# A fused adapter, attention and Sinkhorn kernel: the order of its front phase, one stage deeper

## The chip, the cores and the metric

The kernel runs on one core of one Trainium2 chip. The metric is the time on the device in microseconds (us), from the start of the program to its end; lower is better. Five engines work side by side, each through its own list of instructions in order: TensorE (PE in the profile, with its weight loads as PEld), VectorE (DVE), ScalarE (ACT), GpSimd (POOL) and SyncE (SP, which only issues transfers). They meet at semaphores: an instruction that waits holds up all that stand behind it on its engine.

## The reference, cut to what matters

The input x has 128 samples of 64 tokens and 1024 channels, in float32. Each sample picks one adapter of 8 and one of 64, both of rank 16.

```
h = adapter1(x)                      # (x B1^T) A1^T, rank 16
s = (h*q)(h*k)^T * scale per head    # 4 heads of 256
x = x + (causal sigmoid(4 s)) (h*v)
g = adapter2(x)                      # rank 16
l = rmsnorm(g) W^T + base            # 24 logits per sample and token
H = sinkhorn(l[0:16] / 0.1, 50 row and column rounds)   # 4 x 4 per token
x = x + mix of g's four streams by H + branch(g) spread by a softmax
```

The 50 Sinkhorn rounds are serial: each row sum needs the column factors just made, and each column sum the row factors.

## The kernel before

All work on a pair of samples is done on tiles of 128 partitions (two samples of 64 tokens). The 64 pairs form 16 groups of four. The program is laid out in 32 **slots**. Slots 0 to 15 are the front phase: slot b finishes group b (attention and logits) and starts group b+1. Slots 16 to 31 are the back phase: slot 16+g adds the two results of group g to x and stores it.

The Sinkhorn rounds of 16 pairs (four groups) form a **chain**; there are four, numbered 0 to 3. A chain has 106 **ticks**. An ordinary tick is one half round: DVE multiplies the 4 x 4 matrices by the last factors (`k_weigh`, L1067), DVE sums them (`k_add`, L1074), ACT takes the logarithm (`k_log`, L773) and then an exponential with scale -1, which gives the reciprocal (`k_recip`, L777). The next tick needs that result, so one chain alone runs back and forth between DVE and ACT. Some ticks do other things (normalising the logits, maxima, the switch between halves, the final matrices).

The ticks are spread over the slots by a formula. Each front slot has 12 **tick points** (`A_PTS`), each back slot 8; at point k every chain c runs the ticks that fall due by then:

```
return min(NTICK, max(0, int(RATE * (slot - 4 * c - 4 + part / pts))))
```

What falls due at one point is run in `rounds`: a round holds at most one tick of each chain, and DVE does all its multiplications first and then all its sums. DVE and ACT have the same points; the front's own operations stand between the points in an order written out by hand, one list in the body of each engine.

The operations of group b in the front are, in the order in which they depend on one another:

- `xb(b, 0)`, `xb(b, 1)` (PE, L498, 128 small matmuls; they need the adapter tiles bt and the input xt from DMA), `split` (DVE, L986 and L991), `turn` and `query` (PE, L508, L515), `turned` and `query` (ACT, L727, L732; both together are `front_tail`), `score` (PE, L530);
- `magnitude`, `power`, `logarithm` (ACT, L738, L745, L751, two of each), `minus` (DVE, L997, two), `weight` (ACT, L757, two), `mask` (POOL L1284 and DVE L1007, a half each);
- `attend` (PE, L545), `diag_o` (DVE, L1013), `keep_o` (ACT, L763), `cross` (PE, L555 and L558), `u2` (DVE, L1023 and L1025);
- `turn2` (PE, L565), `turned2` (ACT, L768), `logit` (PE, L571), `logits` (DVE, L1031 to L1039).

Beside these, sixteen `branch` products (PE, L477, eight long matmul halves of 128x256 each) build a table for the back phase; ACT copies each out of PSUM bank 3 (L719). `BRANCH` puts one into each of slots 4 to 7, two into each of slots 8 to 13 and none elsewhere. A second branch product waits until ACT has copied the first.

The factors of a chain pass through PSUM (form `ps<-zone`) where `uv_bank` names a bank, and through SBUF where it says None.

Of the kernel before, what the change touches and what calls it, by code (L numbers as in the profile page):

```python
# [47 lines left out]
NCHAIN = NPAIR // CP  # L48
HALF = 50
NTICK = 2 * HALF + 6  # L50
RATE = 9.64
A_PTS, C_PTS = 12, 8
PACKED = 8

# [8 lines left out]
def rounds(slot, k, pts):  # L63

    def due(c, part):
        return min(NTICK, max(0, int(RATE * (slot - 4 * c - 4 + part / pts))))

    todo = [(c, due(c, k), due(c, k + 1)) for c in range(NCHAIN)]
    for r in range(max(n1 - n0 for _, n0, n1 in todo)):
        yield [(c, n0 + r) for c, n0, n1 in todo if n0 + r < n1]  # L70


def uv_bank(slot, c):
    if slot < NGRP:
        return (1, 6, 7, None)[c]
    if c == 3 and slot < 20:
        return None
    return (None, 2, 3, 2)[c]


def uv_places():
# [25 lines left out]
def program(nc, io):  # L107
    with ExitStack() as ctx:
# [294 lines left out]
        def _(pe):  # L403
# [106 lines left out]
            def query(g):  # L510
                u, body = g % 2, g // 2
                pe.wait_ge(cp_ok[u], body + 1)
                pe.wait_ge(bdm_ok[u], body + 1)
                for h in range(H):
                    mm = pe.matmul(ps[:, 0, h * T:(h + 1) * T], mbd[:, u, h, :],  # L515
                                   btc[:, u, P:P + T], start=True, stop=True)
                mm.then_inc(q_mm[u], 1)
# [62 lines left out]
            for b in range(NGRP):  # L580
                f = b + 1
                more = f < NGRP
                if more:
                    xb(f, 0)
                    xb(f, 1)
                if b == 0:
                    l_table()
                if BRANCH[b]:
                    branch(doubles(b))
                if more:  # L590
                    turn(f)
                    query(f)
                attend(b)
                if more:
                    score(f)
                cross(b)
                if BRANCH[b] == 2:
                    branch(doubles(b) + 1)
                turn2(b)
                logit(b)  # L600


            def turn_u(g, k):
# [48 lines left out]
            def last_weighed():  # L652
                for c, bank in BORROWED:
                    pe.wait_ge(k_w[c], weighed(last_in(c, bank) + 1))
            for k in range(2):
                turn_u(0, k)
            last_weighed()
            for g in range(NGRP):
                for half in range(2):
# [6 lines left out]
        def _(act):  # L666
# [173 lines left out]
            gate_exp()  # L840
            for b in range(NGRP):
                more = b + 1 < NGRP
                magnitude(b, 0)
                magnitude(b, 1)
                ticks(b, 0, A_PTS)
                power(b, 0)
                ticks(b, 1, A_PTS)
                logarithm(b, 0)
                power(b, 1)
                ticks(b, 2, A_PTS)  # L850
                logarithm(b, 1)
                ticks(b, 3, A_PTS)
                if b == 0:
                    l_table()
                if BRANCH[b]:
                    branch(doubles(b))
                ticks(b, 4, A_PTS)
                weight(b, 0)
                ticks(b, 5, A_PTS)
                weight(b, 1)  # L860
                ticks(b, 6, A_PTS)
                if more:
                    front_tail(b + 1)
                ticks(b, 7, A_PTS)
                keep_o(b)
                ticks(b, 8, A_PTS)
                if BRANCH[b] == 2:
                    branch(doubles(b) + 1)
                ticks(b, 9, A_PTS)
                turned2(b)  # L870
                ticks(b, 10, A_PTS)
                ticks(b, 11, A_PTS)


            def turned_u(g, j):
# [19 lines left out]
        def _(dve):  # L895
# [297 lines left out]

            split(0)
            for b in range(NGRP):
                ticks(b, 0, A_PTS)
                ticks(b, 1, A_PTS)
                minus(b, 0)
                ticks(b, 2, A_PTS)
                ticks(b, 3, A_PTS)  # L1200
                minus(b, 1)
                ticks(b, 4, A_PTS)
                if b + 1 < NGRP:
                    split(b + 1)
                ticks(b, 5, A_PTS)
                ticks(b, 6, A_PTS)
                mask(b)
                ticks(b, 7, A_PTS)
                if b == 0:
                    gates()  # L1210
                diag_o(b)
                ticks(b, 8, A_PTS)
                ticks(b, 9, A_PTS)
                u2(b)
                ticks(b, 10, A_PTS)
                logits(b)
                ticks(b, 11, A_PTS)


            def add(g, half, j):  # L1220
# [7 lines left out]
            for g in range(NGRP):  # L1228
                for k in range(C_PTS):
                    if g == 0 and k == 0:  # L1230

                        ticks(NGRP, 0, C_PTS)
                    add(g, k // 4, k % 4)
                    if g or k:
                        ticks(NGRP + g, k, C_PTS)
# [3 lines left out]
        def _(pool):  # L1239
# [55 lines left out]
            for b in range(NGRP):  # L1295
                u, body = b % 2, b // 2
                if b == 0:
# [8 lines left out]
                    fetch(lg_g, tab_lg, 1, 2, l_in)  # L1306
                    spread_l(0)
                else:
                    spread_c(b)
                    spread_l(b)  # L1310
                    if b + 1 < NGRP:
                        spread_m(b + 1)
                    mask(b)
                if b + 3 < NGRP:
                    pool.wait_ge(bdm_ok[1 - u], (b + 1) // 2 + 1)
# [111 lines left out]
```

## Time and profile before

| | |
|---|---|
| time, median of 3 runs | 753.52 us (753.46 to 754.29) |
| the profiled execution, its own time | 760.06 us |
| its span, first to last instruction | 758.3 us |
| busy: PE, PEld, DVE, ACT, POOL | 534.6, 372.3, 484.4, 326.7, 200.9 us |
| mean granted TensorE clock | 0.762 |

The profiled execution is some 6.5 us longer than the median of the unprofiled ones. Busy times are sums over a span in which the stages have different limits, so the share of one engine over the whole span says little; the rows below go by stage. A stage here runs from one group's `u2` to another's: `u2` of groups 0, 3, 7, 11, 13 and 15 starts at 95.8, 137.6, 216.6, 324.5, 391.2 and 444.7 us. The first addition of the back phase starts at 457.4 us, and that of group 7 (slot 23) at 626.2 us.

### The profile page before, as it was taken

How to read it: one execution, taken by the hardware profiler on the slowest of the kernel's cores; microseconds unless marked ns; L12 is line 12 of the kernel's file. 1: busy time of each engine (PE TensorE's matmuls, PEld its weight loads, DVE VectorE, ACT ScalarE, POOL GpSimd, SP SyncE). 2: the span in 40 equal slices, each digit the busy share in tenths (PEclk: the TensorE clock that was granted, in tenths of full speed). 3: DMA queues.
4: the chain of work that ended last, by engine and by line, in shares of the span. 5: the costliest groups of instructions: out<-in, count | busy, mean ns of one | idle time of the engine just before them, and what ended most of it. 6: DMA issues, size and time to landing. Idle time of an engine off the chain costs nothing.

```text
span 758.3 us, 15023 instructions
## 1 busy us (share of the span) xinstructions
PE 534.6 (71%) x5260; PEld 372.3 (49%) x5260; DVE 484.4 (64%) x1218; ACT 326.7 (43%) x1120; POOL 200.9 (26%) x212
## 2 busy tenths in 40 slices
PE   4386578777885576675464257668678679989996
PEld 3375457655654454454443134334344346656653
DVE  5101223565656856858779867999998998984342
ACT  0023144445544645645647553555445444441110
POOL 0110264223333213303021053122232224444430
PEclk9688567866666875665756559667889788999999
DMA  7987527855651534533426301546768689999997
GB/s 281 363 317 243 187 60 239 284 190 193 208 166 38 172 116 150 183 120 128 128 93 232 121 29 56 203 175 223 267 206 298 241 285 323 376 370 405 408 401 288
DMA packets 92046, 166.19 MB, mean 219 GB/s; under 512 B 12405, under 2 KB 62338, under 8 KB 90882
## 3 DMA queue, kind: packets, MB, share of 16 engines
q1 hardware_dynamic: 86850, 146.70, 55.4%
q0 software_dynamic: 3840, 9.77, 4.0%
q10 hardware_dynamic: 1280, 8.75, 2.9%
q8 instruction: 42, 0.69, 0.4%
q14 instruction: 34, 0.28, 0.1%
HBM read 124.62 MB, written 44.76 MB: 223 GB/s over the span
## 4 chain that ended last, share of the span: by engine, by line
issue 30%; DVE 27%; PE 16%; POOL 9%; ACT 6%; DMA 6%; SPq 5%; DVEq 0%; POOLq 0%; ACTq 0%
DVE zone L1067 11%; DVE zone L1074 7%; DVE xt L1226 6%; PE ps L632 5%; DMA cbuf<-tab_t 3%; PE ps L640 3%; ACT zone L773 2%; ACT ps L777 2%; PE ps L437 2%; POOL mbd L1253 2%; POOL m_g L1244 2%; POOL lg_g L1244 2%; POOL c_g L1244 2%; SPq L361 1%; SPq L300 1%
## 5 line engine op out<-in xcount | busy, mean ns | idle before, releaser
L773 ACT ACTIVATE zone<-zone 128x64 f32<-128x64 f32 x396 | 98.8, 250 | 188.0 <-DVE zone L1074 187.5
L632 PE MATMUL ps<-cbuf 128*64 128x256 f32 x1024 | 144.9, 428 | 49.5 <-ACT cbuf L883 21.2
L1067 DVE TENSOR_TENSOR zone<-zone,ps 128x256 f32<-128x256 f32 x353 | 139.7, 416 | 58.5 <-ACT ps L777 57.2
L1074 DVE TENSOR_REDUCE zone<-zone 128x64 f32<-128x256 f32 x388 | 148.4, 413 | 4.0
L632 PEld LDWEIGHTS ps<-cbuf 128*64 128x64 f32 x1024 | 75.7, 151 | 105.2 <-issue 52.6
L1226 DVE TENSOR_TENSOR xt<-xt,ps 128x512 f32<-128x512 f32 x128 | 85.2, 679 | 51.4 <-PE ps L640 44.0
L1343 POOL TENSOR_TENSOR ubuf<-d_all,u_all 128x512 f32<-128x512 f32 x64 | 66.6, 1065 | 111.9 <-PE ps L610 90.5
L1284 POOL TENSOR_TENSOR prob<-prob,con 128x512 f32<-128x512 f32 x16 | 20.4, 1274 | 285.2 <-ACT prob L757 285.2
L498 PE MATMUL ps<-xt,bt 128*32 128x128 f32 x2048 | 84.7, 342 | 15.4 <-issue 15.4
L498 PEld LDWEIGHTS ps<-xt,bt 128*32 128x32 f32 x2048 | 77.6, 156 | 23.0 <-issue 20.2
L777 ACT ACTIVATE ps<-zone 128x64 f32<-128x64 f32 x357 | 81.2, 228 | 11.2
L640 PE MATMUL ps<-av,obd 32*128 32x256 f32 x512 | 78.0, 425 | 0.0
L640 PEld LDWEIGHTS ps<-av,obd 32*128 32x128 f32 x512 | 46.8, 197 | 31.9 <-issue 27.9
L883 ACT ACTIVATE cbuf<-ps 128x512 f32<-128x512 f32 x64 | 36.5, 585 | 51.2 <-PE ps L610 51.2
L997 DVE SCALAR_TENSOR_TENSOR prob<-ps,soft 128x512 f32<-128x512 f32 x32 | 21.9, 688 | 44.1 <-ACT soft L751 43.9
L545 PE MATMUL ps<-prob,bn 128*32 128x256 f32 x128 | 16.0, 585 | 43.0 <-issue 22.2
L508 PE MATMUL ps<-con,btc 128*128 128x128 f32 x16 | 6.5, 407 | 51.9 <-DVE xb L986 51.9
L477 PE MATMUL ps<-ubuf,cbuf 128*128 128x256 f32 x128 | 41.9, 484 | 0.0
L610 PE MATMUL ps<-con,ubuf 128*128 128x128 f32 x256 | 39.6, 303 | 2.2 <-POOL ubuf L1343 2.2
L1330 POOL TENSOR_TENSOR obd<-o_all,con 128x512 f32<-128x512 f32 x16 | 16.6, 1039 | 82.7 <-PE ps L640 74.9
L610 PEld LDWEIGHTS ps<-con,ubuf 128*128 128x128 f32 x256 | 30.7, 153 | 14.4 <-issue 13.2
L555 PEld LDWEIGHTS ps<-cbd,obd 128*128 128x128 f32 x128 | 26.1, 302 | 16.8 <-DVE obd L1013 9.0
(128 smaller groups left out, 636.3 us busy)
## 6 DMA issues: line engine op xcount, KB each, us to landing
xt<-in_x SPq DMA_DIRECT2D x32, 1024.0 KB, 7.4
xt<-in_xrow SPq DMA_DIRECT2D x32, 1024.0 KB, 8.0
out<-xt SPq DMA_DIRECT2D x32, 1024.0 KB, 6.6
bt<-in_bx SPq DMA_DIRECT2D x256, 64.0 KB
cbuf<-tab_t SPq DMA_DIRECT2D x128, 128.0 KB, 3.8
zone<-in_b2g ACTq DMA_DIRECT2D x2, 2048.0 KB, 10.2
cbuf<-in_a2c ACTq DMA_DIRECT2D x4, 1024.0 KB, 10.6
tab_t<-av SPq DMA_DIRECT2D x8, 512.0 KB
```

Source lines behind the costliest of these rows:

```text
L477: mm = pe.matmul(ps[:, 3, (j - j0) * HD:(j - j0 + 1) * HD], a2_tab[:, c * D + g * P:c * D + (g + 1) * P], wbr[:, k * HD:(k + 1) * HD], sta ...
L498: mm = pe.matmul(ps[32 * j:32 * j + 32, 0, w * P:(w + 1) * P], bt[:, u, w, 32 * j:32 * j + 32, c], xt[:, u, j, c * P:(c + 1) * P], start=( ...
L610: mm = pe.transpose(ps[:, j % 2, h * P:(h + 1) * P], ubuf[:, j % 2, h * P:(h + 1) * P], ident)
L632: pe.matmul(ps[64 * q:64 * q + 64, 4 + j, h * HD:(h + 1) * HD], ut[:, u, j, n * P + 64 * q:n * P + 64 * q + 64], t2[:, u, 2 * j + q, :], s ...
L640: mm = pe.matmul(ps[:, 4 + j, h * HD:(h + 1) * HD], obd[rows, u, n * P:(n + 1) * P], av[rows, u, n * HD:(n + 1) * HD], start=False, stop=T ...
L773: act.activation((lrow if row else lcol)[c], small[c], ACT.Ln).then_inc(k_ln[c], 1)
L777: act.activation(uv_at(c, n), (lrow if row else lcol)[c], ACT.Exp, scale=-1.0).then_inc(k_uv[c], 1)
L1067: dve.tensor_tensor(t4(c), (kr if row else kc)[c] .rearrange("p (t i j) -> p t i j", i=4, j=4), bc(uv_at(c, n - 1).rearrange("p (t j) -> p ...
L1074: dve.tensor_reduce(s4(c), t4(c), AX, ALU.add).then_inc(k_sum[c], 1)
L1226: dve.tensor_tensor(v, v, ps[:, 4 + j, :], ALU.add).then_inc(f_ok[j], 1)
L1244: pool.indirect_dma_start(dst[:, g % 2, :], None, tab, bass.IndirectOffsetOnAxis(idx[:, g, k:k + 1], 0)).then_inc(done[g % 2], 16)
L1343: pool.tensor_tensor(ubuf[:, b, :].rearrange("p (k r j) -> p k r j", r=R, j=H), bc(d_all[:, pair, :].rearrange("p (k j) -> p k j", j=H), 2 ...
```

## The change

Nothing is computed differently. Four things are moved.

- **The logits of a group move into the next slot.** PE runs `turn2(b-1)` at the start of slot b, ahead of `xb`, and `logit(b-1)` behind `xb`; ACT's `turned2(b-1)` and DVE's `logits(b-1)` follow. Those of group 15 are done at the start of slot 16.
- **The second branch product** stands ahead of `attend` instead of behind `cross`; ACT copies it out near the end of the slot. In slots 4 to 7, with one branch product, ACT's copy moves to the same end of the slot.
- **The hand-written orders** of ACT and DVE leave a tick point between an operation and the one it reads; DVE's `split` now comes ahead of both `minus`, and `u2` is DVE's last work of a slot.
- **The schedule of the ticks**: a chain begins half a slot later (`LAG` 4.5 instead of 4) and runs at 10.1 ticks a slot instead of 9.64. Chain 2's factors go through SBUF in slot 16, and the banks of the back phase change places.

```
-RATE = 9.64
+RATE = 10.1
+LAG = 4.5
...
-        return min(NTICK, max(0, int(RATE * (slot - 4 * c - 4 + part / pts))))
+        return min(NTICK, max(0, int(RATE * (slot - 4 * c - LAG + part / pts))))
...
-    if c == 3 and slot < 20:
+    if c == 3 and slot < 20 or c == 2 and slot == NGRP:
         return None
-    return (None, 2, 3, 2)[c]
+    return (None, 3, 2, 3)[c]
...
                 f = b + 1
                 more = f < NGRP
+                if b:
+                    turn2(b - 1)
                 if more:
                     xb(f, 0)
                     xb(f, 1)
-                if b == 0:
+                if b:
+                    logit(b - 1)
+                else:
                     l_table()
                 if BRANCH[b]:
                     branch(doubles(b))
                 if more:
                     turn(f)
                     query(f)
+                if BRANCH[b] == 2:
+                    branch(doubles(b) + 1)
                 attend(b)
                 if more:
                     score(f)
                 cross(b)
-                if BRANCH[b] == 2:
-                    branch(doubles(b) + 1)
-                turn2(b)
-                logit(b)
+            turn2(NGRP - 1)
...
-            for k in range(2):
-                turn_u(0, k)
+            turn_u(0, 0)
+            logit(NGRP - 1)
+            turn_u(0, 1)
...
+                ticks(b, 0, A_PTS)
                 magnitude(b, 0)
+                ticks(b, 1, A_PTS)
+                if b:
+                    turned2(b - 1)
                 magnitude(b, 1)
-                ticks(b, 0, A_PTS)
+                ticks(b, 2, A_PTS)
                 power(b, 0)
-                ticks(b, 1, A_PTS)
+                ticks(b, 3, A_PTS)
+                power(b, 1)
+                ticks(b, 4, A_PTS)
                 logarithm(b, 0)
-                power(b, 1)
-                ticks(b, 2, A_PTS)
+                ticks(b, 5, A_PTS)
                 logarithm(b, 1)
-                ticks(b, 3, A_PTS)
...
-                if BRANCH[b]:
+                if BRANCH[b] == 2:
                     branch(doubles(b))
-                ticks(b, 4, A_PTS)
+                ticks(b, 6, A_PTS)
                 weight(b, 0)
-                ticks(b, 5, A_PTS)
+                ticks(b, 7, A_PTS)
                 weight(b, 1)
-                ticks(b, 6, A_PTS)
+                ticks(b, 8, A_PTS)
                 if more:
                     front_tail(b + 1)
-                ticks(b, 7, A_PTS)
+                ticks(b, 9, A_PTS)
                 keep_o(b)
-                ticks(b, 8, A_PTS)
+                if BRANCH[b] == 1:
+                    branch(doubles(b))
+                ticks(b, 10, A_PTS)
                 if BRANCH[b] == 2:
                     branch(doubles(b) + 1)
-                ticks(b, 9, A_PTS)
-                turned2(b)
-                ticks(b, 10, A_PTS)
                 ticks(b, 11, A_PTS)
+            turned2(NGRP - 1)
...
             for b in range(NGRP):
-                ticks(b, 0, A_PTS)
-                ticks(b, 1, A_PTS)
-                minus(b, 0)
-                ticks(b, 2, A_PTS)
-                ticks(b, 3, A_PTS)
-                minus(b, 1)
-                ticks(b, 4, A_PTS)
+                for n in range(4):
+                    ticks(b, n, A_PTS)
                 if b + 1 < NGRP:
                     split(b + 1)
+                ticks(b, 4, A_PTS)
+                if b:
+                    logits(b - 1)
                 ticks(b, 5, A_PTS)
+                minus(b, 0)
                 ticks(b, 6, A_PTS)
-                mask(b)
+                minus(b, 1)
                 ticks(b, 7, A_PTS)
                 if b == 0:
                     gates()
+                ticks(b, 8, A_PTS)
+                mask(b)
+                ticks(b, 9, A_PTS)
                 diag_o(b)
-                ticks(b, 8, A_PTS)
-                ticks(b, 9, A_PTS)
+                ticks(b, 10, A_PTS)
+                ticks(b, 11, A_PTS)
                 u2(b)
-                ticks(b, 10, A_PTS)
-                logits(b)
-                ticks(b, 11, A_PTS)
...
                         ticks(NGRP, 0, C_PTS)
+                        logits(NGRP - 1)
```

GpSimd's list changes in one place only: `spread_m(b + 1)` now stands ahead of `spread_c(b)` and `spread_l(b)`.

The compiled order shows it at three places. First, PE in a slot with two branch products, before. A slot begins with the 64 matmuls of 32x128 of one row (`xb`); the rows `ps<-ubuf,cbuf` are the branch products, `ps<-prob,bn` is `attend`, `ps<-cbd,obd` and `ps<-con,xb` are `cross`, `ps<-con,bn` is `turn2` and `ps<-lbd,b2t` is `logit`.

```order
L498 MATMUL ps<-xt,bt 32x128 x64
L477 MATMUL ps<-ubuf,cbuf 128x256 x4
L508 MATMUL ps<-con,btc 128x128
L515 MATMUL ps<-btc,mbd 128x64 x4
L545 MATMUL ps<-prob,bn 32x256 x4
L530 MATMUL ps<-qt,btc 128x256 x4
L555 MATMUL ps<-cbd,obd 128x64 x4
L558 MATMUL ps<-con,xb 128x64
L477 MATMUL ps<-ubuf,cbuf 128x256 x4
L565 MATMUL ps<-con,bn 128x128
L571 MATMUL ps<-lbd,b2t 128x160
```

The same stretch of PE in the changed kernel, where the line numbers of `xb`, `branch` and `attend` are one higher:

```order
L499 MATMUL ps<-xt,bt 32x128 x64
L572 MATMUL ps<-lbd,b2t 128x160
L478 MATMUL ps<-ubuf,cbuf 128x256 x4
L509 MATMUL ps<-con,btc 128x128
L516 MATMUL ps<-btc,mbd 128x64 x4
L478 MATMUL ps<-ubuf,cbuf 128x256 x4
L546 MATMUL ps<-prob,bn 32x256 x4
L531 MATMUL ps<-qt,btc 128x256 x4
L556 MATMUL ps<-cbd,obd 128x64 x4
L559 MATMUL ps<-con,xb 128x64
```

The second branch product went from behind `cross` to ahead of `attend`, and `turn2` and `logit`, which closed the slot, now stand in the next one; `logit` is behind the 64 matmuls of `xb`.

Second, ACT from `keep_o` (`o_all<-ps`) in slot 9, before. The pairs of `zone<-zone` and `ps<-zone` of 128x64 are the logarithm and the exponential of one chain's tick (two rows `zone<-zone` of 128x256 are the switch between a chain's halves); `av<-ps` copies out the second branch product and `b2t<-ps` is `turned2`.

```order
L763 ACTIVATE o_all<-ps 128x256
L773 ACTIVATE zone<-zone 128x64
L777 ACTIVATE ps<-zone 128x64
L719 ACTIVATE av<-ps 128x512
L773 ACTIVATE zone<-zone 128x64
L777 ACTIVATE ps<-zone 128x64
L773 ACTIVATE zone<-zone 128x64
L777 ACTIVATE ps<-zone 128x64
L768 ACTIVATE b2t<-ps 128x128
```

The same place in the changed kernel:

```order
L768 ACTIVATE o_all<-ps 128x256
L787 ACTIVATE zone<-zone 128x256
L788 ACTIVATE zone<-zone 128x256
L778 ACTIVATE zone<-zone 128x64
L782 ACTIVATE ps<-zone 128x64
L724 ACTIVATE av<-ps 128x512
L778 ACTIVATE zone<-zone 128x64
L782 ACTIVATE ps<-zone 128x64
L778 ACTIVATE zone<-zone 128x64
L782 ACTIVATE ps<-zone 128x64
L778 ACTIVATE zone<-zone 128x64
L782 ACTIVATE ps<-zone 128x64
```

The copy of the second branch product still stands one tick point behind `keep_o`, but `turned2` no longer follows it, and PE makes what it copies ahead of `attend` now.

Third, DVE from `u2` (`bn<-ps,con`, `u_all<-ps`) in a slot with one chain, before; a row `zone<-zone,ps` and a row `zone<-zone` are a tick, the three rows from `lg_all<-ps` on are `logits`, and `prob<-ps,soft` is the first `minus`.

```order
L1023 TENSOR_TENSOR bn<-ps,con 128x128
L1025 COPY u_all<-ps 128x64
L1067 TENSOR_TENSOR zone<-zone,ps 128x256
L1074 TENSOR_REDUCE zone<-zone 128x64
L1031 COPY lg_all<-ps 128x96
L1036 TENSOR_TENSOR gy<-ps,u_all 128x64
L1039 TENSOR_REDUCE ms_all<-gy 128x4
L1067 TENSOR_TENSOR zone<-zone,ps 128x256
L1074 TENSOR_REDUCE zone<-zone 128x64
L1067 TENSOR_TENSOR zone<-zone,ps 128x256
L1074 TENSOR_REDUCE zone<-zone 128x64
L997 SCALAR_TENSOR_TENSOR prob<-ps,soft 128x512
```

The same place in the changed kernel, where `btc<-ps,con`, `xb<-ps,con` and `btc<-btc` are `split` of the group after next:

```order
L1032 TENSOR_TENSOR bn<-ps,con 128x128
L1034 COPY u_all<-ps 128x64
L1076 TENSOR_TENSOR zone<-zone,ps 128x256
L1083 TENSOR_REDUCE zone<-zone 128x64
L1076 TENSOR_TENSOR zone<-zone,ps 128x256
L1083 TENSOR_REDUCE zone<-zone 128x64
L1076 TENSOR_TENSOR zone<-zone,ps 128x256
L1083 TENSOR_REDUCE zone<-zone 128x64
L995 TENSOR_TENSOR btc<-ps,con 128x128
L995 TENSOR_TENSOR xb<-ps,con 128x128
L1000 TENSOR_TENSOR btc<-btc 128x64
L1076 TENSOR_TENSOR zone<-zone,ps 128x256
```

Before, `logits` came one tick after `u2`, and `split` behind both `minus` (outside these rows). Now three ticks stand between `u2` and `split`, and `logits` follows after one more.

## Rows read from the trace of the kernel before

**Rows 1.** Windows: us; busy of PE, PEld, DVE, ACT, POOL; clock, DMA share, GB/s.

```profile
95.80:137.60 41.80, 33.25 (x498) 26.79 (x498) 12.85 (x37) 17.00 (x36) 24.47 (x28) 0.74 0.54 180
137.60:216.60 79.00, 60.26 (x696) 46.33 (x696) 47.17 (x125) 41.34 (x124) 25.16 (x28) 0.68 0.61 199
216.60:324.50 107.90, 71.82 (x721) 53.76 (x722) 73.65 (x203) 58.45 (x202) 25.29 (x28) 0.69 0.44 144
324.50:391.20 66.70, 38.16 (x365) 29.12 (x365) 49.95 (x141) 36.55 (x135) 12.20 (x13) 0.63 0.37 118
391.20:444.70 53.50, 21.92 (x195) 16.34 (x194) 42.70 (x122) 32.64 (x123) 3.52 (x4) 0.60 0.37 128
457.40:626.20 168.80, 123.78 (x792) 72.73 (x794) 156.33 (x384) 84.75 (x336) 41.46 (x40) 0.81 0.62 218
```

**Rows 2.** Waits of DVE, 137.6 to 444.7 us: total us, times, longest.

```profile
DVE zone L1067 <- ACT ps L777: 46.6, 51, 4.2
DVE prob L997 <- ACT soft L751: 16.9, 13, 1.8
DVE bn L1023 <- PE ps L558: 14.6, 11, 3.2
DVE lg_all L1031 <- PE ps L571: 7.8, 7, 1.9
DVE obd L1013 <- PE ps L545: 3.3, 8, 0.5
```

**Rows 3.** Waits of ACT in the same stretch.

```profile
ACT av L719 <- PE ps L477: 36.7, 8, 6.7
```

**Rows 4.** Timeline, slots 9 and 13, round a second branch product: start, duration.

```profile
270.36 3.73 PE L477 MATMUL ps<-ubuf,cbuf 128*128 128x256 f32 x8
...
274.18 0.60 ACT L719 ACTIVATE av<-ps 128x512 f32<-128x512 f32 x1 [6.73 <-PE ps L477]
...
275.22 0.85 DVE L1067 TENSOR_TENSOR zone<-zone,ps 128x256 f32<-128x256 f32 x2 [4.19 <-ACT ps L777]
...
395.60 0.42 DVE L1067 TENSOR_TENSOR zone<-zone,ps 128x256 f32<-128x256 f32 x1 [3.99 <-ACT ps L777]
```

**Rows 5.** Timeline of DVE in slot 6, with one chain.

```profile
186.73 0.42 DVE L1067 TENSOR_TENSOR zone<-zone,ps 128x256 f32<-128x256 f32 x1 [0.58 <-ACT ps L777]
...
187.52 0.68 DVE L997 SCALAR_TENSOR_TENSOR prob<-ps,soft 128x512 f32<-128x512 f32 x1
...
188.19 0.42 DVE L1067 TENSOR_TENSOR zone<-zone,ps 128x256 f32<-128x256 f32 x1
```

**Rows 6.** Timeline of slot 1, which has no ticks.

```profile
99.40 5.93 PE L498 MATMUL ps<-xt,bt 128*32 128x128 f32 x128
...
100.78 1.23 ACT L757 ACTIVATE prob<-prob 128x512 f32<-128x512 f32 x2 [0.33 <-DVE prob L997]
...
105.94 0.68 DVE L1007 TENSOR_TENSOR prob<-prob,con 128x512 f32<-128x512 f32 x1
...
107.11 0.64 PE L545 MATMUL ps<-prob,bn 128*32 128x256 f32 x8
...
109.17 1.08 PE L555 MATMUL ps<-cbd,obd 128*128 128x64 f32 x8 [0.77 <-issue]
...
110.50 0.29 DVE L1023 TENSOR_TENSOR bn<-ps,con 128x128 f32<-128x128 f32 x1 [1.91 <-PE ps L558]
...
111.07 0.44 PE L565 MATMUL ps<-con,bn 128*128 128x128 f32 x1 [0.60 <-DVE u_all L1025]
```

**Rows 7.** Timeline of PE within `xb` of group 10.

```profile
254.31 1.22 PE L498 MATMUL ps<-xt,bt 128*32 128x128 f32 x17 [3.89 <-issue]
```

**Rows 8.** Groups by line on DVE: count, busy us, mean ns, idle before.

```profile
L1074 DVE TENSOR_REDUCE zone<-zone 128x64 f32<-128x256 f32 x388 | 148.4, 413 | 4.0
L1067 DVE TENSOR_TENSOR zone<-zone,ps 128x256 f32<-128x256 f32 x353 | 139.7, 416 | 58.5 <-ACT ps L777 57.2
L1067 DVE TENSOR_TENSOR zone<-zone 128x256 f32<-128x256 f32 x35 | 21.0, 600 | 3.9 <-ACT zone L777 3.9
```

More of the change, by code:

```diff
@@ L1308, in _ @@
                 else:
+                    if b + 1 < NGRP:
+                        spread_m(b + 1)
                     spread_c(b)
                     spread_l(b)
-                    if b + 1 < NGRP:
-                        spread_m(b + 1)
                     mask(b)
```

## Prediction

> **What bounds the kernel now.** I first read the windows by stage [rows 1]. Slots 1 to 3 have no ticks: 41.8 us in which DVE is busy 12.9. In slots 4 to 7 (one chain) DVE is busy 47.2 of 79.0 us, in slots 8 to 11 (two) 73.7 of 107.9, in 12 and 13 (three) 50.0 of 66.7, in 14 and 15 42.7 of 53.5. PE is not the limit in slots 8 to 15 either, and the DMA share is 0.37 to 0.44. So the front waits in turns, engine for engine. In the back phase to slot 22 DVE is busy 156.3 of 168.8 us: that part is bound by DVE's own work. From slot 23 on the change moves only the dates of some ticks.
>
> Then I read what DVE waits for between 137.6 and 444.7 us [rows 2]: 46.6 us for the reciprocals of the ticks, 16.9 for the logarithms ahead of `minus`, 14.6 for `cross` ahead of `u2`, 7.8 for `logit`, 3.3 for `attend`. Adding the busy times of the four stages (213.5) gives 93.6 us of 307.1 not busy, so these rows tell nearly all of it.
>
> The largest wait for a reciprocal is not a tick's own. ACT waits 36.7 us for branch products [rows 3]. In slot 9 PE computes the second product behind `cross` until 274.1; ACT stands still for it 6.73 us, its ticks behind it, and DVE waits 4.19 us; in slot 13 it is 3.99 us [rows 4]. Slots 8 to 13 each have one such wait, by the waits' longest value none over 4.2. I take six of 3.9 us: 23.5 us, half of the 46.6.
>
> What a tick needs by itself: one chain alone turns in 188.19 - 186.73 = 1.46 us, although a `minus` of 0.68 us stands between [rows 5]. DVE waits 0.58 us a turn while ACT works, so an operation of DVE that is ready costs nothing there. That is the argument for one operation per tick point.
>
> **The change part by part.**
>
> *Second branch product.* The same eight matmul halves now run ahead of `attend`, and ACT reaches the copy two rounds of ticks behind `diag_o`. PE has it done by then: it needs the first product's copy, which ACT makes behind its fifth tick point, and then 3.7 us, while `weight` and `mask` come three and four points later. What covers it is PE's own idle time ahead of `attend`. The 23.5 us go; DVE then meets the ordinary wait of 0.3 to 0.6 us six times. **-20 us.** Without the cover (if `attend` had to wait for the product) up to 3.7 us a slot would return.
>
> *Each operation a tick point behind what it reads, and the logits a slot later.* The other waits are 16.9 + 14.6 + 7.8 + 3.3 = 42.6 us, and some of the ticks' 23.1 that are left. Bounds: nothing gained, if DVE only meets its tick waits sooner; all of 42.6, if every one is covered. When DVE no longer stands at a `minus`, it comes to a tick whose reciprocal ACT has not yet made. I take a bit over half as coming back, since 5 of 12 points of a slot now have no DVE operation between ticks to fill the wait: **-19 us.** The wait ahead of `u2` should go nearly to nothing: it now is two ticks (2.9 us) behind `diag_o`, and in slot 1 `u2` starts 1.33 us after `cross` does [rows 6].
>
> *New: PE's start of the slot.* Now `turn2` waits for `u2`, `xb` for `turn2`, and `split` for `xb`, with only the first four tick points between on DVE. From `u2` to `turn2` it is 0.57 us, then 0.44, then 5 us of `xb` (5.93 in slot 1) [rows 6]: about 6.1. DVE's three ticks and `u2` take 3 x 1.46 + 0.5 = 4.9. So in slots 4 to 8 `split` waits some 1.2 us: **+5 us.** With two chains the four points take 6.5 us or more, and it is hidden.
>
> *Slots 1 to 3.* No tick fills them, and the order is serial: `turn2` 0.57 + 0.44, `xb` 5.7, `split` 0.6, `logits` 0.65, two `minus` 1.3, the second `weight` 0.7, `mask` 0.7, `attend` to `cross` 2.06, `cross` to `u2` 1.33, and 0.3 between: 14.35 us a slot [rows 5, 6], three of them 43.1 against 41.8: **+1 us.** Before, both `minus` lay under `xb`; this is the one place where the new order is longer in itself. Slot 0 is set by its tables and stays.
>
> *The schedule.* Counting by the formula, slots 4 to 15 hold 216 ticks instead of 221, but 3.5 of the 221 stood behind the last `u2`; so up to that point it is 1.5 fewer, **-1 us**. From the first addition on there are 206 instead of 200. A tick is 0.416 + 0.413 us of DVE [rows 8], 0.83, where it overlaps its neighbour less; the stage is bound by DVE: 6 x 0.83 = **+5 us** (bounds 0, if it falls into waits, and 5). Slots 16 to 18 also hold 40 rounds instead of 35, many of one tick; inside the 5. Each chain still ends where it did, so no group of the back phase starts sooner.
>
> *Chain 2 through SBUF in slot 16.* Some nine multiplications change from 416 to 600 ns [rows 8]: 9 x 0.18 = **+1.7 us**.
>
> That form is dearer on average only. The Trainium skill, "SBUF — State Buffer", section "Who interferes with whom", says that a VectorE tensor_tensor with both inputs in SBUF contends with GpSimd's reads, and the one that issues second blocks fully. The mean of 600 against 416 ns agrees with it. Were all nine to hit a GpSimd operation, the sum would be larger by some 7 us; by the row it is not.
>
> Taken together: -20 - 19 + 5 + 1 - 1 + 5 + 1.7 = -27.3 us; with about 2 us less in slots 4 and 5, where chain 0 begins half a slot later and the slot has 5 ticks instead of 9, -29. The profiled execution of 760.1 would be 731; from the median of 753.5, 6.5 lower, it is **724.5 us**.
>
> **The rivals.**
>
> *Most of it comes back (gain under 17 us).* DVE's second kind of wait returns wholly, as waits for ticks, and only the branch copies are saved: -20 + 5 + 1 - 1 + 5 + 1.7 - 2 = -10, 743 us. For it: the granted clock of PE is 0.63 to 0.69 in slots 4 to 13 [rows 1], so `cross` and `attend` stay slow, and a chain of 12 rounds a slot still needs its trips to ACT. Against it: slot 6 turned in 1.46 us with a `minus` inside. Chance 0.2.
>
> *All of the waits of the second kind are covered:* -19 becomes -42, which gives 701; halfway, 712. For it: in the back phase, with three chains and one addition a point, DVE is at 93%. Against it: one chain alone cannot fill DVE. Chance 0.12 for under 712.
>
> *Slower: `xb` becomes the path.* PE stopped 3.89 us inside `xb` of group 10 with nothing to wait for that the profile shows [rows 7]. Before, `split` came behind six tick points' worth of work and hid it; now four. One such stop in each of slots 4 to 14 would cost 11 x 3.9 = 43 us, 767 us. It decides from 29 / 11 = 2.6 us a slot. Against it: it is one row, and with two and three chains part of the stop stays hidden. Chance 0.08.
>
> *The change doesn't do what it says:* the slot's path is PE's and DMA's, not the waits; slots 1 to 3 run at 13.9 us a slot with the same `xb`, so those of 20 to 33 us are not bound by it. Within 0.2% (1.5 us, about what a measurement of this kernel can tell): 0.03.
>
> **How the numbers follow.** Forecast (712 to 737 us) 0.57, small gain 0.2, larger gain 0.12, no change 0.03, slower 0.08. The range of 705 to 746 takes in the smaller gain down to a third and part of the larger one, and leaves out about 2 in 10. Faster: 0.57 + 0.2 + 0.12 = 0.89; same 0.03; slower 0.08.
>
> **What would show it.** ACT's wait for the branch copy falls from 36.7 us to under 5, and no wait of DVE for a reciprocal in slots 8 to 13 is over 2 us. `u2` of group 15 starts at 406 to 412 us instead of 444.7; from there to the end it is some 6 us longer than 313.6. In slots 4 to 7 DVE shows a wait of about 1 us for `xb` ahead of `split`. Slots 1 to 3 take 42 to 44 us. It is wrong if `xb` stops more often, if the adapter loads, which SyncE issues behind the store of the branch results, come late in the shorter slots, or if ACT, which with three chains serves three ticks and one front operation in a round, becomes the limit.

## The result, and the profile after

The changed kernel takes 734.9 us (median of 4 runs) against 753.9 for the kernel before on the same chip: ratio 0.974, interval 0.970 to 0.979. It is 19 us faster where 29 were forecast. The later runs were made on four other chips, on which the kernel before took 757 to 759 us; there the comparison is the ratio. The profiled execution of the kernel before took 760.1 us, 6.2 above its median, that of the changed kernel 735.5, only 0.7 above: by stage the two differ by 24.6 us, and not by 19.

The windows of the profiled execution (span 733.7 us), cut at the same starts of `u2` and at the same additions as [rows 1]; columns as there.

```profile
95.50:143.50 48.00, 36.29 (x498) 28.92 (x498) 14.55 (x36) 16.19 (x36) 24.12 (x27) 0.71 0.55 175
143.50:222.40 78.90, 56.50 (x697) 44.94 (x696) 48.49 (x123) 39.43 (x121) 26.61 (x30) 0.69 0.55 178
222.40:311.90 89.50, 68.17 (x728) 53.13 (x728) 73.12 (x202) 59.07 (x204) 25.76 (x28) 0.75 0.53 173
311.90:368.20 56.30, 34.56 (x365) 26.46 (x364) 50.48 (x138) 36.95 (x137) 11.97 (x13) 0.71 0.47 154
368.20:415.60 47.40, 18.92 (x188) 13.67 (x187) 43.08 (x125) 31.84 (x121) 3.51 (x4) 0.57 0.42 145
427.90:601.40 173.50, 126.50 (x792) 74.41 (x794) 156.15 (x388) 86.87 (x342) 41.89 (x40) 0.80 0.61 212
```

Against [rows 1], slots 8 to 15 are 34.9 us shorter (18.4, 10.4 and 6.1), at the same busy time of DVE. Slots 1 to 3 are 6.2 us longer, slots 4 to 7 the same, slots 16 to 22 4.7 us longer. So the front's one- and no-chain slots gave nothing or lost.

What DVE waits for between 143.5 and 415.6 us, and below it the one wait of PE that the branch products still make; these answer to [rows 2, 3].

```profile
DVE zone L1076 <- ACT ps L782: 22.8, 46, 1.2
DVE btc L995 <- PE ps L499: 20.3, 7, 7.2
DVE bn L1032 <- PE ps L559: 6.8, 6, 3.0
...
DVE obd L1022 <- PE ps L546: 1.7, 4, 0.5
...
DVE prob L1006 <- ACT soft L756: 0.5, 1, 0.5
```

```profile
PE ps L478 <- ACT av L724: 15.4, 6, 4.6
```

The waits for reciprocals went from 46.6 us to 22.8 and none is over 1.2 us; ACT no longer waits for a branch product at all, and PE waits for the first copy (15.4 us), in stages that became shorter all the same. The waits at `minus`, `logits`, `diag_o` and `u2` together went from 42.6 us to 9.0. In their place stands a wait that [rows 2] did not have: DVE at `split`, 20.3 us for `xb`, of which 15.6 in slots 4 to 7.

The timeline of slot 5 shows how it comes about: `u2`, `turn2`, `xb`, `split`.

```profile
163.43 0.28 DVE L1032 TENSOR_TENSOR bn<-ps,con 128x128 f32<-128x128 f32 x1
...
164.00 0.44 PE L566 MATMUL ps<-con,bn 128*128 128x128 f32 x1 [2.16 <-DVE u_all L1034]
...
164.37 6.27 PE L499 MATMUL ps<-xt,bt 128*32 128x128 f32 x128
170.72 0.29 DVE L995 TENSOR_TENSOR btc<-ps,con 128x128 f32<-128x128 f32 x1 [2.92 <-PE ps L499]
```

From `u2` to `split` it is 7.3 us, not the 6.1 of the forecast, because `xb` took 6.27 us instead of 5. The longest of these waits is the one of slot 4:

```profile
143.75 0.21 DVE L1034 COPY u_all<-ps 128x64 f32<-128x64 f32 x1
151.12 0.29 DVE L995 TENSOR_TENSOR btc<-ps,con 128x128 f32<-128x128 f32 x1 [7.15 <-PE ps L499]
```

Chain 0 now begins half a slot later, so in slot 4 no tick falls due at the four points ahead of `split`, and DVE has nothing to do but wait for the whole of `turn2` and `xb`.

And slot 2, without ticks; it answers to [rows 6].

```profile
120.46 1.28 DVE L1006 SCALAR_TENSOR_TENSOR prob<-ps,soft 128x512 f32<-128x512 f32 x2
121.17 1.23 ACT L762 ACTIVATE prob<-prob 128x512 f32<-128x512 f32 x2 [5.35 <-DVE prob L1006]
121.88 1.27 POOL L1293 TENSOR_TENSOR prob<-prob,con 128x512 f32<-128x512 f32 x1 [9.08 <-ACT prob L762]
...
122.43 1.27 DVE L1016 TENSOR_TENSOR prob<-prob,con 128x512 f32<-128x512 f32 x1 [0.70 <-ACT prob L762]
...
123.80 0.64 PE L546 MATMUL ps<-prob,bn 128*32 128x256 f32 x8 [2.65 <-POOL prob L1293]
...
125.82 1.94 PE L556 MATMUL ps<-cbd,obd 128*128 128x64 f32 x8 [0.74 <-DVE obd L1022]
```

Everything from `minus` to `attend` is now in series, while PE stands idle (2.65 us); the halves of the mask on GpSimd and DVE run at the same time, and DVE's takes 1.27 us instead of 0.68; and `cross` behind it takes 1.94 us instead of 1.08.

### The profile page after: what moved, and what is told of

It is laid out like the page before. It is cut to its first block, busy times and chain, and to the rows that moved or that the text cites. A ratio compares the mean times of both kernels' runs of the same rounds, so it can differ in the third digit from the quotient of the medians.

```text
span 733.7 us, 15023 instructions
## 1 busy us (share of the span) xinstructions
PE 523.4 (71%) x5260; PEld 367.1 (50%) x5260; DVE 486.9 (66%) x1218; ACT 326.0 (44%) x1120; POOL 202.7 (28%) x212
## 4 chain that ended last, share of the span: by engine, by line
DVE 39%; issue 18%; PE 16%; SPq 7%; ACT 7%; DMA 7%; POOL 6%; DVEq 0%; POOLq 0%
DVE zone L1076 15%; DVE zone L1083 10%; DVE xt L1234 7%; PE ps L636 4%; PE ps L499 4%; ACT zone L778 3%; DMA cbuf<-tab_t 3%; ACT ps L782 3%; SPq L301 3%; PE ps L438 2%; PE ps L644 2%; SPq L362 2%; SPq L289 1%; DMA tab_m<-av 1%; POOL mbd L1262 1%
## 5 line engine op out<-in xcount | busy, mean ns | idle before, releaser
L1076 DVE TENSOR_TENSOR zone<-zone,ps 128x256 f32<-128x256 f32 x346 | 137.4, 416 | 43.9 <-ACT ps L782 43.0
L636 PEld LDWEIGHTS ps<-cbuf 128*64 128x64 f32 x1024 | 75.9, 151 | 107.9 <-issue 60.0
L1234 DVE TENSOR_TENSOR xt<-xt,ps 128x512 f32<-128x512 f32 x128 | 85.2, 679 | 43.3 <-PE ps L644 41.8
L499 PE MATMUL ps<-xt,bt 128*32 128x128 f32 x2048 | 90.4, 356 | 14.1 <-issue 12.2
L499 PEld LDWEIGHTS ps<-xt,bt 128*32 128x32 f32 x2048 | 81.4, 158 | 23.2 <-issue 18.4
L1293 POOL TENSOR_TENSOR prob<-prob,con 128x512 f32<-128x512 f32 x16 | 20.3, 1268 | 255.5 <-ACT prob L762 255.5
L782 ACT ACTIVATE ps<-zone 128x64 f32<-128x64 f32 x350 | 79.6, 228 | 10.9
L892 ACT ACTIVATE cbuf<-ps 128x512 f32<-128x512 f32 x64 | 36.5, 584 | 53.9 <-PE ps L614 53.9
L546 PE MATMUL ps<-prob,bn 128*32 128x256 f32 x128 | 14.3, 525 | 61.7 <-issue 22.2
L995 DVE TENSOR_TENSOR btc<-ps,con 128x128 f32<-128x128 f32 x16 | 4.6, 286 | 79.8 <-PE ps L499 79.7
L478 PE MATMUL ps<-ubuf,cbuf 128*128 128x256 f32 x128 | 35.6, 428 | 15.4 <-ACT av L724 15.4
L614 PE MATMUL ps<-con,ubuf 128*128 128x128 f32 x256 | 41.2, 312 | 3.2 <-POOL ubuf L1352 3.2
L614 PEld LDWEIGHTS ps<-con,ubuf 128*128 128x128 f32 x256 | 32.1, 158 | 15.4 <-issue 14.8
L478 PEld LDWEIGHTS ps<-ubuf,cbuf 128*128 128x128 f32 x128 | 26.5, 216 | 19.9 <-ACT av L724 16.2
L546 PEld LDWEIGHTS ps<-prob,bn 128*32 128x32 f32 x128 | 3.3, 123 | 65.7 <-issue 47.2
## 6 DMA issues: line engine op xcount, KB each, us to landing
zone<-in_b2g ACTq DMA_DIRECT2D x2, 2048.0 KB, 10.1
```

The lines of the kernel that those rows point to most:

```text
L478: mm = pe.matmul(ps[:, 3, (j - j0) * HD:(j - j0 + 1) * HD], a2_tab[:, c * D + g * P:c * D + (g + 1) * P], wbr[:, k * HD:(k + 1) * HD], sta ...
L499: mm = pe.matmul(ps[32 * j:32 * j + 32, 0, w * P:(w + 1) * P], bt[:, u, w, 32 * j:32 * j + 32, c], xt[:, u, j, c * P:(c + 1) * P], start=( ...
L614: mm = pe.transpose(ps[:, j % 2, h * P:(h + 1) * P], ubuf[:, j % 2, h * P:(h + 1) * P], ident)
L636: pe.matmul(ps[64 * q:64 * q + 64, 4 + j, h * HD:(h + 1) * HD], ut[:, u, j, n * P + 64 * q:n * P + 64 * q + 64], t2[:, u, 2 * j + q, :], s ...
L782: act.activation(uv_at(c, n), (lrow if row else lcol)[c], ACT.Exp, scale=-1.0).then_inc(k_uv[c], 1)
L892: act.activation(ut[:, u, j, :], ps[:, b, :], ACT.Copy).then_inc(ut_ok[b], 1)
```

## The experiments

All times of stages below are from one profiled execution of each kernel, in us, between the starts of `u2` as above. Two executions of one kernel (the changed one; e7 and e10; e4 and e9) differ by up to some 3 us in a stage, so a smaller difference in one stage says nothing by itself.

| kernel | slots 1-3 | 4-7 | 8-11 | 12-13 | 14-15 | 16-22 | ratio to before |
|---|---|---|---|---|---|---|---|
| before | 41.8 | 79.0 | 107.9 | 66.7 | 53.5 | 168.8 | 1 |
| changed | 48.0 | 78.9 | 89.5 | 56.3 | 47.4 | 173.5 | 0.974 (0.970 to 0.979) |
| changed, once more | 47.6 | 78.8 | 88.5 | 56.7 | 47.3 | 172.9 | 0.968 (0.960 to 0.976) |
| e1 branch only | 42.4 | 79.0 | 95.1 | 59.6 | 49.2 | 169.3 | 0.966 (0.958 to 0.975) |
| e2 schedule only | 42.3 | 79.7 | 104.6 | 61.7 | 55.5 | 173.2 | 0.998 (0.993 to 1.002) |
| e7 both of these | 36.2 | 79.4 | 96.8 | 57.0 | 51.6 | 173.6 | 0.977 (0.970 to 0.984) |
| e10 the same again | 36.0 | 79.7 | 94.0 | 57.6 | 51.7 | 171.6 | 0.985 (0.977 to 0.994) |
| e3 changed, branch back | 48.6 | 77.5 | 101.5 | 61.5 | 50.8 | 173.1 | 0.999 (0.995 to 1.003) |
| e4 minus first | 39.5 | 76.1 | 89.4 | 56.4 | 47.3 | 173.5 | 0.959 (0.953 to 0.965) |
| e9 the same again | 36.5 | 79.2 | 90.5 | 56.3 | 47.3 | 173.5 | 0.960 (0.954 to 0.965) |
| e5 xb first | 47.3 | 74.2 | 86.3 | 56.3 | 47.7 | 173.3 | 0.960 (0.952 to 0.968) |
| e6 both | 49.1 | 77.1 | 86.1 | 56.4 | 47.7 | 175.0 | 0.964 (0.956 to 0.972) |
| e8 both, each in its place | 37.3 | 77.6 | 87.5 | 56.3 | 47.7 | 172.9 | 0.953 (0.947 to 0.958) |

**e1: the kernel before, with the second branch product alone moved.**

```
+                if BRANCH[b] == 2:
+                    branch(doubles(b) + 1)
                 attend(b)
                 ...
                 cross(b)
-                if BRANCH[b] == 2:
-                    branch(doubles(b) + 1)
```

> The kernel before with one edit: PE makes the second branch product ahead of attend instead of behind cross; everything else, also the tick schedule and the logits, stays. Theory (the term of -20 us in the sum): the six waits of DVE of 3.4 to 4.2 us in slots 8 to 13 go, the kernel takes 732 to 737 us, and ACT's wait for the branch copies falls from 36.7 us to under 8. Rival (the wait is only taken over by the next one, and the gain is that of the deeper stage and the order of the ticks): 745 us or more.

Measured: 730.4 us, ratio 0.966. ACT's wait for branch products, which answers to [rows 3]:

```profile
ACT av L719 <- PE ps L477: 2.8, 1, 2.8
```

And DVE's waits between 134.9 and 417.8 us, which answer to [rows 2]:

```profile
DVE zone L1067 <- ACT ps L777: 23.3, 46, 2.8
DVE prob L997 <- ACT soft L751: 16.9, 13, 1.8
DVE lg_all L1031 <- PE ps L571: 10.1, 10, 1.9
DVE bn L1023 <- PE ps L558: 9.1, 6, 3.2
DVE obd L1013 <- PE ps L545: 7.1, 8, 2.1
```

Slots 8 to 15 are 24.2 us shorter; the other stages of the table changed by 0.6 us at most, and ahead of them the first `u2` came 3.3 us earlier, which the edit doesn't explain. The waits for reciprocals fell from 46.6 us to 23.3, as far as they did with the whole change (22.8), while the four other waits stayed at 43.2 in sum. The theory held, with more than its 20 us (the time came 1.6 us under its bounds, on a chip on which the kernel before took 759.0); and this one edit alone is as fast as the whole change, as far as the intervals can tell.

**e3: the changed kernel, with the product put back behind `cross`.** The edit is the reverse of e1's.

> The changed kernel with the second branch product put back behind cross on PE; ACT's order stays the changed one. Theory: ACT's copy stands two rounds behind keep_o and waits again, and the next slot's turn2 and xb start 3 us later, in each of slots 8 to 13: 12 to 20 us slower than the changed kernel's 735, so 747 to 755. Rival (with the logits in the next slot the place of the product no longer matters): 735 to 739.

Measured: 756.4 us, ratio 0.999. Waits of ACT and DVE between 145.2 and 436.5 us:

```profile
ACT av L724 <- PE ps L478: 26.3, 6, 5.7
```

```profile
DVE zone L1076 <- ACT ps L782: 42.2, 53, 4.2
DVE btc L995 <- PE ps L499: 16.7, 5, 7.1
```

The long waits are back (4.2 us the longest, as in [rows 2]), and all of the gain is gone; the time is 1.4 us above the theory's bounds, on the slower chip. Everything else in the change is, in sum, worth nothing that can be told from the noise: against the kernel before, slots 8 to 15 are 14.3 us and slots 4 to 7 1.5 us shorter here, slots 1 to 3 6.8 and slots 16 to 22 4.3 longer.

**e2: the schedule of the ticks alone, in the kernel before.**

```
-RATE = 9.64
+RATE = 10.1
+LAG = 4.5
```

> The kernel before with the new tick schedule alone (10.1 ticks a slot, begun half a slot later), its old orders and its old banks. Theory: the schedule is no gain by itself; 216 instead of 221 ticks up to slot 15, six more behind the first addition: -1 to -5 us in the front (slots 4 and 5 hold fewer ticks), +3 to +5 us behind it, in all 751 to 757 us. Rival (the denser schedule is what made the kernel faster): 745 us or less.

Measured: 755.4 us, ratio 0.998; no difference can be told. Slots 8 to 13 win 8.3 us, slots 14 and 15 lose 2.0 and slots 16 to 22 lose 4.4. The last is also a test of the SBUF term: here chain 2 stays in PSUM in slot 16, and the stage takes 173.2 us, against 173.5 in the changed kernel. So the 4.7 us there are the new schedule's and not the SBUF form's.

They are not DVE's own work either. In slots 16 to 22 DVE is busy 156.3 us before, 156.2 changed and 156.0 here. What grew is its idle time, from 12.5 to 17.3 us, most of it the waits for reciprocals in this stage, before and changed:

```profile
DVE zone L1067 <- ACT ps L777: 6.9, 16, 0.7
DVE zone L1067 <- ACT zone L777: 3.9, 6, 0.8
```

```profile
DVE zone L1076 <- ACT ps L782: 7.5, 18, 0.7
DVE zone L1076 <- ACT zone L782: 7.5, 9, 1.9
```

Slots 16 to 18 hold 40 rounds instead of 35, so more of them have a single tick, and nothing stands between it and the wait for its reciprocal. That this is the reason is argued from the formula and these rows; no run has the ticks without the rounds.

**e7: e1 and e2 together.** Against the changed kernel it lacks only the deeper stage.

> The kernel before with two edits: the second branch product ahead of attend, and the new tick schedule. Against the changed kernel only the deeper stage (logits a slot later, one tick point between operations) is missing. By stage it should read, between the starts of u2: slots 1 to 3 42 us, slots 8 to 15 some 199 to 204 us. Theory A (the new order of ACT and DVE is what shortens slots 8 to 15 by 11 us beyond the branch product): slots 8 to 15 take 200 us or more against the changed kernel's 193, total 730 to 735. Theory B (it is the schedule, which has fewer ticks there and pairs them better): slots 8 to 15 take 192 to 196 us, total 724 to 729.

Measured: 738.8 us, ratio 0.977. Slots 8 to 15 take 205.4 us (203.3 in e10) against 193.2 of the changed kernel, which is theory A's side: the deeper stage with its orders of ACT and DVE is worth 10 to 12 us there. The new schedule added nothing to e1, whose slots 8 to 15 took 203.9 us; the 8.3 us that it won in e2 were not won here. The total missed theory A's bounds by 4 us, although slots 1 to 3 took 36.2 us where 42 were expected.

**e4 and e9: the changed kernel, with both `minus` ahead of `split` in slots 1 to 3.**

```
+                early = 1 <= b < 4
+                if early:
+                    minus(b, 0)
+                    minus(b, 1)
                 for n in range(4):
                     ticks(b, n, A_PTS)
                 split(b + 1)
                 ...
                 mask(b)
+                if early:
+                    logits(b - 1)
```

In these slots the three calls are left out at their old places, which the cut does not show.

> The changed kernel with both minus put ahead of split, and logits behind mask, on DVE in slots 1 to 3 alone, which have no ticks. Theory (these slots grew from 13.9 to 16.0 us because minus, weight and mask now stand in series behind xb): each of the three slots gets shorter by 1.5 to 2 us, 4 to 6 us in all, so 729 to 731 us. Rival (the slots grew because PE works at a lower granted clock or the transfers come later): no more than 1 us, 734 to 736.

> The kernel with minus first in slots 1 to 3 once more, on the chip of the one with both edits, for comparison: 723 to 729 us.

Measured: 725.9 us, ratio 0.959, and 725.7, ratio 0.960. Slots 1 to 3 went from 48.0 us to 39.5 and 36.5, more than the 4 to 6 forecast. The windows of these slots in the two executions:

```profile
95.40:134.90 39.50, 32.75 (x498) 26.34 (x498) 14.96 (x37) 16.53 (x36) 23.95 (x28) 0.77 0.56 181
```

```profile
95.40:131.90 36.50, 29.36 (x498) 23.91 (x498) 15.06 (x37) 16.49 (x36) 24.60 (x28) 0.87 0.61 201
```

The stage less PE's busy time is the part that the order makes: 8.6 us before, 11.7 changed, 6.8 and 7.1 here. So of the growth by 6.2 us, 3.1 are serial order and 3.0 are PE busy for longer with the same 498 matmuls, at a granted clock of 0.71 instead of 0.74. The edit takes away 4.6 to 4.9 us of the first kind; the rest goes with the granted clock (0.71, 0.77, 0.87). The total fell below the 729 to 731 us of the theory; its ratio is 1.5 points under the changed kernel's 0.974 and 0.9 under its 0.968.

**e5: `xb` ahead of `turn2` in all slots** (`turned2` on ACT behind the fourth tick point).

```
-                if b:
-                    turn2(b - 1)
                 if more:
                     xb(f, 0)
                     xb(f, 1)
+                if b:
+                    turn2(b - 1)
```

> The changed kernel with xb of the next group ahead of turn2 on PE, so that xb no longer waits for u2; ACT's turned2 moves two tick points later to fit. Theory (the path from u2 over turn2 and xb to split sets slots 1 to 7, where DVE waits 35 us for xb): xb starts 1 to 1.5 us earlier in a slot without ticks and 1 to 3 us in one with a single chain; 6 to 12 us less, so 723 to 729 us, and DVE's wait for xb in slots 4 to 7 falls from 15.6 us to under 8. Rival (the transfers of the adapter tiles or the turn between engines set these slots): 732 to 736 us, the wait going over to another one.

Measured: 728.8 us, ratio 0.960. The changed kernel, on the same chip:

> The changed kernel once more, on the chip of these two, for comparison: 732 to 738 us.

Measured: 733.1 us, ratio 0.968. Slots 4 to 7 are 4.6 us shorter and 8 to 11 2.2. DVE's wait for `xb` in slots 4 to 7:

```profile
DVE btc L995 <- PE ps L499: 11.6, 3, 5.6
```

It was to fall under 8 us and fell from 15.6 to 11.6. The direction of the theory holds; its lower bound of 6 us does not, and the two intervals overlap. Slots 8 to 11 are as short in e6 and e8, which have the same edit there (86.1 and 87.5 us); the 74.2 us of slots 4 to 7 did not come again (77.1 and 77.6).

**e6: both edits in all their slots; e8: `xb` first from slot 4 on only.**

> xb ahead of turn2 in all slots, and both minus ahead of split in slots 1 to 3. Theory: the two gains lie on different parts of a slot's path and nearly add: 718 to 726 us. Rival (both shorten the same wait for xb, or DMA becomes the limit of slots 1 to 3 once they are under 14 us): no better than the better one of the two by more than 1 us.

Measured: 732.4 us, ratio 0.964: no better than e5, as the rival had said, but for another reason. ACT in slots 1 to 3 shows it:

```profile
ACT b2t L773 <- PE ps L566: 20.1, 3, 6.9
```

`turned2` waits for a `turn2` that stands behind `xb`, and the logarithms that the early `minus` needs stand behind `turned2`. One instruction in the wrong place took back the whole of the other edit in these slots: e8, where it stands back, has them at 37.3 us instead of 49.1.

> The changed kernel with both minus ahead of split in slots 1 to 3, and xb ahead of turn2 from slot 4 on only. In the kernel with both edits in all slots, ACT's logarithms of slots 1 to 3 stood behind a turned2 that waited up to 6.9 us for xb. Theory: without that, the gains of the two edits add: slots 1 to 3 40 us, 4 to 7 74 us, 8 to 11 86 us, the total 716 to 720 us. Rival (the transfers of the adapter tiles set slots 4 to 7 once slots 1 to 3 are short): slots 4 to 7 stay at 77 us or more, total 722 to 726.

Measured: 720.8 us, ratio 0.953, the fastest kernel of the study, 4.7% under the kernel before; e9, on the same chip, took 725.7. The total lies between the bounds of the theory and those of the rival. Slots 1 to 3 and 8 to 11 came near the forecast (37.3 for 40, 87.5 for 86), slots 4 to 7 did not: 77.6 us, what the rival had said. There DVE waits for `xb`, and PE stands still ahead of or in `xb`:

```profile
DVE btc L999 <- PE ps L499: 14.5, 3, 8.0
...
PE ps L499 <- issue: 6.0, 3, 3.1
```

The longest of the three, in slot 7, with the transfers of SyncE that belong to it:

```profile
173.09 8.60 SPq L301 DMA_DIRECT2D bt<-in_bx  x16
...
181.74 0.94 SPq L306 DMA_DIRECT2D xt<-in_x  x2
...
191.49 5.58 PE L499 MATMUL ps<-xt,bt 128*32 128x128 f32 x128 [3.11 <-issue]
```

The profile gives no releaser here, but the trace has the semaphores. `xb` waits for both halves of x; the second half was issued behind the sixteen adapter tiles, and its semaphore had its last update at 191.29 us, 0.2 us before `xb` began. In slot 4 it is the same: the last update at 134.04, `xb` at 134.24, a stop of 2.3 us. So 5.4 of the 6.0 us are the rival's mechanism, the transfers, x rather than the adapter tiles. In slot 7 of e5 and e6 `xb` stops 3.5 and 4.3 us in the same way (last update 199.51 and 202.77, start 199.70 and 202.97), and in slot 7 of the changed kernel the profile itself names it (waits of PE, 143.5 to 222.4 us):

```profile
PE ps L499 <- DMA xt<-in_x: 1.4, 1, 1.4
```

Only the third stop of e8, 0.6 us, is inside `xb`, as the one of [rows 7] was.

**e10: e7 once more.**

> The kernel with the branch product moved and the new schedule, once more. In its first execution slots 1 to 3 took 36.2 us at a granted TensorE clock of 0.90, where the kernel before, whose order there is the same, took 41.8 us at 0.74. Theory (the clock there differs from execution to execution, whatever the order): slots 1 to 3 take 36 to 42 us, longer where the clock is lower, PE's idle time in them stays 8 to 9 us, and slots 4 to 15 repeat within 2 us. Rival (something in the edits shortens slots 1 to 3): 36 us again at 0.90.

Measured: 739.3 us. The windows of slots 1 to 3, first e7, then e10:

```profile
95.30:131.50 36.20, 27.33 (x498) 21.71 (x498) 13.51 (x37) 17.03 (x36) 23.68 (x26) 0.90 0.56 178
```

```profile
96.60:132.60 36.00, 27.31 (x498) 21.70 (x498) 13.51 (x36) 17.01 (x36) 23.62 (x26) 0.90 0.55 175
```

It came again, as the rival had said, in the only two executions of this kernel that were profiled; for e4 and e9, one kernel twice, it was 0.77 and 0.87, so it can differ between executions too. The order in these slots is that of the kernel before, of e1 and of e2 (41.8 to 42.4 us at 0.73 to 0.74), and PE's idle part is the same 8.5 to 8.9 us in all five. The rival's reason is not shown: neither edit touches these slots, and e1 and e2, each with one of the two, have them at 0.73. What decides between 0.73 and 0.90 is not settled. Slots 4 to 15 repeated within 2 us in sum, though slots 8 to 11 differ by 2.8.

## Why the prediction was right, and where its sizes were off

The sign, the place and the range held, and the main term is shown by e1 and e3. The size was 19 us where the sum had 29. More than half of the difference is not in the terms: the forecast took the 6.5 us by which the profiled execution of the kernel before exceeded its median off both kernels, and in the changed kernel they were 0.7. Between the two profiled executions the sum had 29 us and the spans differ by 24.6. By stage the sum had -37 us in slots 4 to 15 (measured -35.0), +1 in slots 1 to 3 (+6.2) and +6.7 in slots 16 to 22 (+4.7). So slots 1 to 3 are where it was furthest off. Term by term:

- *Second branch product, -20.* e1 measures -24.2 us in its stages; putting it back in e3 costs 20.6. Right in mechanism and about right in size: I let 0.6 us come back for each of the six waits, and in e1 nothing came back.
- *Waits one tick point behind, -19.* The waits named fell by 33.6 us, from 42.6 to 9.0. I expected more than half of them to come back as waits for ticks, and none did: those are 22.8 us here and 23.3 in e1, where 23.1 were left. What came instead is the next term.
- *PE's start of the slot, +5.* As a wait of DVE it measured 20.3 us, 15.6 of them in slots 4 to 7. This was the term that was mis-sized most, against the one before it, and luck kept their sum right: -33.6 and +20.3 are -13.3 us, the forecast had -14, and by stage the order measures 10 to 12 us in slots 8 to 15 (changed against e7 and e10) and under 1 in slots 4 to 7. The loop u2, turn2, xb, split was seen, with three ticks of DVE to cover it. In slot 4 there is none, because of the later start of chain 0, and DVE waits 7.2 us. In slots 5 to 8 DVE is ready 4.1 to 4.4 us after the start of `u2` and not 4.9, and waits 1.8 to 3.7 us where 1.2 were forecast; in slot 7 `xb` begins 1.4 us late, behind the transfer of x. And `xb` was taken at 5 us. It takes 4.9 us at a granted clock of 0.74 and 6.2 at 0.57:

```profile
159.50:164.40 4.90, 4.90 (x130) 4.54 (x129) 3.24 (x10) 2.83 (x9) 0.00 (x0) 0.74 0.91 373
```

```profile
164.40:170.60 6.20, 6.20 (x130) 5.52 (x129) 2.37 (x7) 3.23 (x10) 0.00 (x0) 0.57 0.80 328
```

The first is `xb` of group 6 before, the second the same after. In slot 6 of the changed kernel it took 4.9 us again, so which level a stretch gets cannot be read from the order alone.
- *Slots 1 to 3, +1.* It was +6.2. Half is PE's longer busy time; the sum of the serial steps also took `cross` to `u2` at 1.33 us from a stretch at the full level (2.4 after, at half of it), and `mask` at 0.7, where both halves now collide.
- *Ticks moved behind the first addition, +5.* +4.7 measured, +4.4 in e2. The number is right by luck: it was worked out as 6 x 0.83 us of DVE's own work, and DVE's busy time in the stage did not grow. What grew is its waiting, 4.8 us (see e2).
- *Chain 2 through SBUF, +1.7.* Not seen: e2 without it takes the same time. The 42 multiplications of that form in the changed kernel have a mean of 564 ns against 600 before. The collision that the Trainium skill tells of ("SBUF — State Buffer", "Who interferes with whom": two SBUF inputs on VectorE against a GpSimd read) does show in slot 2 above, where the mask on DVE takes 1.27 us beside GpSimd's 1.27 us, and 0.68 alone [rows 6].
- *Fewer ticks in slots 4 and 5, -2.* Not seen: slots 4 to 7 stayed at 78.9 us, and at 79.7 in e2. The same later start left slot 4 without ticks ahead of `split`.

Of the signs that were named, three did not come: slots 1 to 3 take 48.0 us and not 42 to 44, `u2` of group 15 starts at 415.6 us and not at 406 to 412, and DVE's waits for `xb` in slots 4 to 7 are not about 1 us but 1.8 to 7.2.

The rival *most of it comes back* (743 us) was wrong in its mechanism: no wait for ticks came back. The rival *`xb` becomes the path* was right in its place, slots 4 to 8, and not in its reason: of the stops inside `xb` that it counted on, one in each slot, the changed kernel has a single one over 0.3 us, 0.7 us in slot 9. There the path is the start of `xb` behind `turn2` and its own length, and with two and three chains the wait is hidden.

## What to carry to other kernels

When operations of one round are spread over in-order engines, first look for the one whose input stands latest on another engine: one group of eight matmul halves moved on PE gave as much as the whole change here (ratio 0.966), and the rest of a large reordering gave nothing that can be told in sum. A deeper stage helps slots that have other work to fill it (10 to 12 us in slots 8 to 15) and hurts those that have none (3 us in slots 1 to 3), so such an order should differ between them: e4 is 1 to 1.5% and e8 1.5 to 2% below the changed kernel. And a wait that is removed must be followed round the loop to the next one that bounds it, before it is put into a sum.

## What the runs showed of the hardware

The granted clock of TensorE differed from 0.73 to 0.90 over slots 1 to 3 between kernels with the same order there, and the stage took 42 or 36 us with it; the 128 matmuls of `xb` in slots 2 and 3 took 6.1 and 6.2 us before, and 3.7 in e7. Eight matmuls of `cross` take 1.94 us at half of the full level, instead of 1.08 at the full one. An early stage can thus move a comparison by 6 us, about 0.8%, without any edit to it.

The stops inside a run of `xb` that have no releaser share one thing. Over 0.3 us long there are 13 of them in the 13 traces, of 0.4 to 3.9 us, that of [rows 7] among them, and each ends 2.3 to 2.6 us after the start of a 16 KB packet of the DMA queue q8, whose kind the profile calls instruction; a trace has 42 such packets, most of them with no such stop. This points to PE waiting for its own instructions. It is a coincidence in time that always holds, and no run here tested it as a cause.
